# First layer norm's scaling moved from VectorE to ScalarE, with a shift from GpSimd, and a second multiplication in the late-query spread

**Profile.** One profiled execution on the slowest core, in us unless ns is written; L12 is line 12 of the kernel. 1 busy time (PEld: TensorE's weight loads), 2 busy tenths in 40 slices (PEclk: granted clock), 3 DMA queues, 4 the chain that ended last, 5 costly groups with the idle time before them and its releaser, 6 DMA issues.

```text
span 480.5 us, 9238 instructions
## 1 busy us (share of the span) xinstructions
PE 454.4 (95%) x3048; PEld 318.1 (66%) x3078; DVE 342.3 (71%) x806; ACT 259.4 (54%) x489; POOL 353.2 (74%) x393
## 2 busy tenths in 40 slices
PE   3488999999999999999999899999999999999997
PEld 3445677666776667766667576666666666666685
DVE  4668988889988898888788546556565656665422
ACT  8452777677777777767677663332323232333231
POOL 4743888897988778887678978686868685958353
PEclk9799999999999999999999899999999999999999
DMA  7456424343443323333330040405050505050501
GB/s 217 143 156 198 124 91 128 108 127 99 124 131 99 122 92 100 123 113 112 90 90 16 5 175 1 177 1 198 0 201 0 199 1 199 1 198 1 198 1 44
DMA packets 37127, 50.45 MB, mean 105 GB/s; under 512 B 5208, under 2 KB 29816, under 8 KB 36056
## 3 DMA queue, kind: packets, MB, share of 16 engines
q1 hardware_dynamic: 35624, 47.37, 30.3%
q10 hardware_dynamic: 1456, 2.49, 1.7%
HBM read 38.30 MB, written 10.63 MB: 102 GB/s over the span
## 4 chain that ended last, share of the span: by engine, by line
PE 85%; DVE 9%; issue 2%; POOL 2%; DMA 1%; ACT 0%; SPq 0%; DVEq 0%; ACTq 0%
PE ps_b L1248 13%; PE ps_s L1104 9%; PE ps_o L1158 9%; PE ps_s L1051 8%; PE ps_s L1053 8%; PE ps_s L1052 8%; PE ps_s L1138 5%; PE ps_s L1102 5%; DVE mx L868 4%; PE ps_s L1142 3%; DVE xn L783 1%; PE ps_t L1171 1%; PE ps_a L1202 1%; POOL ex L564 1%; PE ps_t L1186 1%
## 5 line engine op out<-in xcount | busy, mean ns | idle before, releaser
L868 DVE TENSOR_REDUCE mx<-ps_s 128x2 f32<-128x512 f32 (+1 forms) x192 | 125.8, 683 | 25.6 <-PE ps_s L1104 23.7
L675 ACT ACTIVATE probs<-ps_s 128x512 f32<-128x512 f32 x192 | 108.5, 594 | 44.2 <-PE ps_s L1138 26.6
L583 POOL TENSOR_TENSOR v_ones<-v_ones,k_apart 128x512 f32<-128x512 f32 x64 | 84.6, 1326 | 46.6 <-DVE v_ones L1004 45.9
L742 ACT ACTIVATE turned<-ps_s 128x512 f32<-128x512 f32 x80 | 47.9, 599 | 103.6 <-PE ps_s L1053 103.6
L1004 DVE TENSOR_TENSOR v_ones<-turned,ps_s 128x512 f32<-128x512 f32 x80 | 54.6, 683 | 63.6 <-PE ps_s L1053 47.3
L1104 PE MATMUL ps_s<-k_apart,q_all 96*128 96x512 f32 x192 | 95.3, 515 | 1.3 <-DVE mx L868 0.8
L541 POOL TENSOR_SCALAR_AFFINE_SELECT probs<-probs 128x512 f32<-128x512 f32 (+1 forms) x96 | 75.4, 796 | 26.6 <-ACT probs L675 26.0
L1248 PE MATMUL ps_b<-v_ones,wd_sb 128*128 128x512 f32 (+1 forms) x160 | 73.0, 565 | 0.0
L1158 PE MATMUL ps_o<-probs,v_ones 128*32 128x128 f32 (+1 forms) x1024 | 52.2, 333 | 1.4 <-POOL probs L541 1.4
L494 POOL TENSOR_SCALAR q_late<-q_all,own 104x512 fp32r<-104x512 f32 x32 | 50.3, 1580 | 3.8 <-DMA q_all<-mT 3.8
L1102 PE MATMUL ps_s<-mask_q,ident_b 128*128 128x256 bf16 (+1 forms) x162 | 49.3, 304 | 2.8 <-issue 1.6
(11 more groups left out here) (177 smaller groups left out, 854.4 us busy)
## 6 DMA issues: line engine op xcount, KB each, us to landing
k_apart<-comb_rows SPq DMA_DIRECT2D x8, 2048.0 KB, 7.4
qk_rows<-hilo SPq DMA_DIRECT2D x32, 256.0 KB, 2.3
k_apart<-qk_rows SPq DMA_DIRECT2D x188, 32.0 KB
q_all<-qk_rows SPq DMA_DIRECT2D x45, 128.0 KB, 2.9
k_late<-qk_rows SPq DMA_DIRECT2D x48, 64.0 KB, 2.0
out<-x_all SPq DMA_DIRECT2D x7, 256.0 KB, 2.4
wmod_sb<-in_wgu ACTq DMA_DIRECT2D x5, 256.0 KB, 3.0
q_all<-mT SPq DMA_DIRECT2D x64, 8.0 KB
```

Source lines behind the costliest of these rows:

```text
L583: g.tensor_tensor(h, h, w.rearrange("i (t e p) -> i e t p", t=T, e=E)[:, k - NSH], ALU.mult).then_inc(hid_weighed, 1)
L675: s.activation(probs[u][:, 512 * half:512 * half + 512], ps_s[2 + r % 2][:, :], ACT.Exp, scale=SCALE).then_inc(exp_done, 1)
L868: v.reduce_max(mx[:, 1 if heads == 2 else 0, NG * a + head:NG * a + head + heads], ps_s[r % 2][:, :].rearrange("p (g q) -> p g q", g=heads ...
```

**Starting point.**

| | before |
|---|---|
| median of 3 runs | 483.26 us |
| profiled execution: its own time | 483.07 us |
| its span in the profile | 480.5 us |
| PE busy | 454.4 us, 95% |
| PEld busy | 318.1 us, 66% |
| DVE busy | 342.3 us, 71% |
| ACT busy | 259.4 us, 54% |
| POOL busy | 353.2 us, 74% |
| granted TensorE clock, mean | 0.989 of full speed |
| DVE busy in 48 to 258 us | 185.71 of 210 us |
| ACT busy in 48 to 258 us | 155.16 of 210 us |
| POOL busy in 48 to 258 us | 172.08 of 210 us |
| PE busy in 48 to 258 us | 207.09 of 210 us |
| late queries made by GpSimd (L494) | 32 instructions, 50.3 us, 1580 ns each |

**Reference program.**

```python
mod = (_silu(L0_c) @ L0_wmod).reshape(16, 6, 1, -1)
sa, ca, ga, sb, cb, gb = (mod[:, k] for k in range(6))
ga = (2 * (ga >= 0) - 1) * jnp.maximum(jnp.abs(ga), 0.25)      # gb in the same way
h = _layernorm(x) * (1 + ca) + sa                              # (x - m) / sqrt(v + 1e-5)
Q, K, V = rope(heads(h @ Wq)), rope(heads(h @ Wk)), heads(h @ Wv)
attn = softmax(where(causal, Q @ K.T / sqrt(8), -inf))
x = x + ga * ((attn @ V).merged() @ Wo)
h = _layernorm(x) * (1 + cb) + sb
y = sum over the 2 best of 8 experts of comb[n, e] * (silu(h @ Wg[e].T) * (h @ Wu[e].T)) @ Wd[e].T
return x + gb * (y + shared_experts(h))
```

**Patch.** For every sequence after the first, the two instructions `(x - mean) * rstd` on VectorE become two ScalarE activations `x * rstd + shift`. GpSimd makes the shift, `-mean * rstd`, right after `rstd`, in two further instructions on 128x2 elements, and `stats` of the next sequence now waits for the shift instead of `rstd`. ScalarE runs the new stage with the key -7.60 + 16 n, which for the sequences in full flow lies between `late_act.0` (8.04 modulo 16) and `on_copy` (8.45 modulo 16), and for sequence 1 between `h1_high` of sequence 0 (0.95) and `clear_k.1` (10.83). In the second part, GpSimd's instruction that spreads the late queries has a second multiplication, by 1.0. The first sequence is scaled on VectorE as before.

```diff
--- before.py
+++ after.py
@@ -68,12 +68,12 @@
         exp.10 61.11, exp.11 63.13, values.2 64.71, values.3 64.72, values.4 66.30, o_turn 70.12,
         on_turn 73.04, wo 74.13""",
     "act": """
-        h1 0.00, h1_high 0.95, hi 11.15, v_copy 12.93, m_copy 44.19, late_act.1 49.01, aexp.0 50.95,
+        norm -7.60, h1 0.00, h1_high 0.95, hi 11.15, v_copy 12.93, m_copy 44.19, late_act.1 49.01, aexp.0 50.95,
         aexp.1 51.10, aexp.2 51.66, aexp.3 52.04, aexp.4 54.74, aexp.5 55.61, late_act.0 56.04,
         aexp.6 56.66, aexp.7 56.78, aexp.8 60.27, aexp.9 60.53, aexp.10 60.99, aexp.11 61.83, o_copy 67.23,
         on_copy 72.45""",
     "dve": """
-        stats 0.00, norm 13.84, h1_low 17.07, rope.0 24.42, rope.1 28.58, dmax.0 46.11, dmax.1 46.19,
+        stats 0.00, h1_low 17.07, rope.0 24.42, rope.1 28.58, dmax.0 46.11, dmax.1 46.19,
         dmax.2 47.66, dmax.3 47.71, dmax.4 47.91, dmax.5 48.75, dmax.6 49.71, dmax.7 55.07, dmax.8 56.56,
         dmax.9 57.52, dmax.10 61.08, dmax.11 61.24, neg 61.40, onorm 89.90, gated 93.68""",
     "pool": """
@@ -194,6 +194,7 @@
         mv1 = sb("mv1", [P, NT, 2])
         ve1 = sb("ve1", [P, NT])
         rstd1 = sb("rstd1", [P, NT])
+        shift1 = sb("shift1", [P, NT])
         xn1 = sb("xn1", [P, NT, D])
         h1T = sb("h1T", [P, S])
         h1_hi = sb("h1_hi", [P, S], F32R)
@@ -282,6 +283,7 @@
             sem("wqk_hi_done"), sem("wqk_lo_done"), sem("h1_hi_done"), sem("h1_lo_done"))
         w_loaded, route_consts = sem("w_loaded"), sem("route_consts")
 
+        ln1_mean, ln1_shift = sem("ln1_mean"), sem("ln1_shift")
         ln1_stats, ln1_mv, ln1_var, ln1_rstd, xn1_ready = (
             sem("ln1_stats"), sem("ln1_mv"), sem("ln1_var"), sem("ln1_rstd"), sem("xn1_ready"))
         xT1_ready, h1_copied, qk_ready, v_ready = sem("xT1_ready"), sem("h1_copied"), sem("qk_ready"), sem("v_ready")
@@ -452,6 +454,10 @@
                 if b > 0:
                     pool.wait_ge(xn1_ready, NT * b)
                 variance_power(b, mv1, ve1, rstd1, ln1_mv, ln1_var, ln1_rstd)
+                pool.wait_ge(ln1_rstd, b + 1)
+                g.tensor_tensor(ve1[:, :], mv1[:, :, 0], rstd1[:, :], ALU.mult).then_inc(ln1_mean, 1)
+                pool.wait_ge(ln1_mean, b + 1)
+                g.tensor_scalar(shift1[:, :], ve1[:, :], -1.0, 1.0, ALU.mult, ALU.mult).then_inc(ln1_shift, 1)
 
             link(g.memset(ident[:, :], 0.0))
             link(g.affine_select(out=ident[:, :], in_=ident[:, :], compare_op=ALU.not_equal, fill=1.0,
@@ -492,7 +498,7 @@
                 if b >= NL:
                     pool.wait_ge(exp_scores, NR * (b - NL + 1))
                 g.tensor_scalar(q_late[b % NL][0:KM, :, g2, :], q_all[b % NQ][0:KM, :, P:S].bitcast(F32),
-                                own[0:KM, g2:g2 + 1], None, ALU.mult).then_inc(late_odd, 1)
+                                own[0:KM, g2:g2 + 1], 1.0, ALU.mult, ALU.mult).then_inc(late_odd, 1)
 
             def ones_v(_, n):
                 pool.wait_ge(v_clear[n], 1)
@@ -614,6 +620,13 @@
                 return s.activation(dst, src, ACT.Identity, scale=mod[:, b, which:which + 1],
                                     bias=mod[:, b, which + 1:which + 2])
 
+            def norm(b):
+                act.wait_ge(ln1_shift, b + 1)
+                act.wait_ge(xT1_ready, b)
+                for t in range(NT):
+                    s.activation(xn1[:, t, :], x_all[:, NT * b + t, :], ACT.Identity, scale=rstd1[:, t:t + 1],
+                                 bias=shift1[:, t:t + 1]).then_inc(xn1_ready, 1)
+
             def h1(b):
                 if b == 0:
                     act.wait_ge(mod_stored, 1)
@@ -756,8 +769,8 @@
                     s.activation(gy[:, S * j:S * j + S], y, ACT.Copy,
                                  scale=gb[:, 2 * i + j:2 * i + j + 1]).then_inc(y_copied, 1)
 
...
+                        "on_copy": on_copy, "h2": h2, "h2hi": h2_high, "silu": silu_of, "y_copy": y_copy}, {("norm", 0)})
 
         @block.vector
         def _(dve):
@@ -789,14 +802,12 @@
                 else:
                     dve.wait_ge(x_early if b < 4 else x_rest, 16)
                     dve.wait_ge(xn1_ready, NT * b)
-                    dve.wait_ge(ln1_rstd, b)
+                    dve.wait_ge(ln1_shift, b)
                 layer_stats(b, NT, NT * b, st1, mv1, ln1_stats, ln1_mv)
 
-            def norm(b):
-                dve.wait_ge(ln1_rstd, b + 1)
-                if b > 0:
-                    dve.wait_ge(xT1_ready, b)
-                normalised(NT, NT * b, mv1, rstd1, xn1, xn1_ready)
+            def norm_first():
+                dve.wait_ge(ln1_rstd, 1)
+                normalised(NT, 0, mv1, rstd1, xn1, xn1_ready)
 
             def magnitude(raw, minus, sign, out_, done):
                 link(v.tensor_scalar(sign, raw, 0.0, 2.0, ALU.is_ge, ALU.mult))
@@ -812,7 +823,7 @@
             stats(0)
             dve.wait_ge(cT_ready, 1)
             v.tensor_copy(cT[:, :], ps_o[:, 0:B]).then_inc(cT_copied, 1)
-            norm(0)
+            norm_first()
             dve.wait_ge(qkv_loaded, 16 * 2)
             pairs = wqkv_sb[:, 0:2 * D].rearrange("p (n o) -> p n o", o=2)
             swapped = wturn_sb[:, :].rearrange("p (n o) -> p n o", o=2)
@@ -1012,9 +1023,9 @@
                     v.tensor_tensor(tiles, turned_y.rearrange("p (t d) -> p t d", d=D), tiles, ALU.add
                                     ).then_inc(out_ready, 1)
 
-            run("dve", {"gate_sizes": gate_sizes, "h1_low": h1_low, "stats": stats, "norm": norm, "rope": rope_turn, "dmax": row_max, "neg": neg,
+            run("dve", {"gate_sizes": gate_sizes, "h1_low": h1_low, "stats": stats, "rope": rope_turn, "dmax": row_max, "neg": neg,
                         "onorm": onorm, "gated": gated_of, "stats2": stats2, "norm2": norm2, "route": route,
-                        "comb_copy": comb_copy, "h2lo": h2_low, "hid": hidden, "final": final}, {("stats", 0), ("norm", 0)})
+                        "comb_copy": comb_copy, "h2lo": h2_low, "hid": hidden, "final": final}, {("stats", 0)})
 
         @block.tensor
         def _(pe):
```

More of the change, by code:

```diff
@@ L757, in y_copy @@
                                  scale=gb[:, 2 * i + j:2 * i + j + 1]).then_inc(y_copied, 1)
-            run("act", {"clear_k": clear_k, "clear_v": clear_v, "load_down": load_down, "get_first": get_first, "w_load": w_load, "w_high": w_high, "h1": h1, "h1_high": h1_high, "v_copy": v_copy, "hi": hi, "m_copy": m_copy, "aexp": exp, "late_act": late_by_act, "o_copy": o_copy,
-                        "on_copy": on_copy, "h2": h2, "h2hi": h2_high, "silu": silu_of, "y_copy": y_copy})
+            run("act", {"norm": norm, "clear_k": clear_k, "clear_v": clear_v, "load_down": load_down, "get_first": get_first, "w_load": w_load, "w_high": w_high, "h1": h1, "h1_high": h1_high, "v_copy": v_copy, "hi": hi, "m_copy": m_copy, "aexp": exp, "late_act": late_by_act, "o_copy": o_copy,
+                        "on_copy": on_copy, "h2": h2, "h2hi": h2_high, "silu": silu_of, "y_copy": y_copy}, {("norm", 0)})
         @block.vector
```

**After the run.** Slower: a run takes 1.8% more time than it did.

The changed kernel takes 492.06 us (median of 4 runs, 491.08 to 494.35), the kernel before beside it 483.56 us. The ratio is 1.0177 with a 95% interval of 1.0137 to 1.0218: about 8.5 us slower.

The account below looks back on a forecast made before the run. VectorE was taken to set the pace at the row maxima. Gain 0.8 us less 0.45 us on ScalarE, net 0.35 us for 15 sequences: 483.3 - 5.2 + 1.2 (start), about 479.3 us, range 474 to 484.5 us.

Parts of the forecast that it names:

- VectorE sets the pace behind its scaling: Attention part, row maxima after the scaling pair: VectorE limits; removing the pair frees about 1.6 us, counted as 0.8 us per sequence.
- VectorE stands still behind GpSimd in the scaling: Scaling pair before the maxima: takes 1.67 us on VectorE, which waits while GpSimd's subtraction runs beside it until 220.72 us.
- ScalarE's pair costs 0.5 us: Two activations of 257 ns before the copy feeding the output projection: 0.28 us of slack, 0.45 us charged per sequence.
- The start costs 1.2 us: First sequences: ScalarE waits for sequence 1's shift before a 3.62 us clearing; first high part 0.8 to 1.5 us later.
- GpSimd's shift is off the path: GpSimd's two new instructions add some 0.6 us per sequence, claimed to delay nothing that limits the kernel.
- The second multiplication counts as nothing: GpSimd's late-query spread: no effect on time claimed, since late queries are ready long before use.
- The strongest way to the other side: ScalarE's 0.5 us delays projection, exponentials, late scores fully; VectorE's freed time lies under TensorE's work: 487 us; slower had 0.18.

**Why the prediction was wrong.**

The prediction was 479.3 us, 4 us faster; measured were 492.06 us, 8.5 us slower. **The main cause is the place that ScalarE's new work got in its fixed order.** With nothing changed but that place, moved behind the copies of the values for every sequence, the kernel took 482.44 us in place of 492.06 us. Point by point:

- **VectorE sets the pace behind its scaling, and its relief brings 0.8 us per sequence: wrong, and this turned the sign.** With the scaling left out on every engine, the time from sequence to sequence fell only from 14.84 us to 14.72 us, and the kernel by about 1.8 us in place of 12 us (ratios to before of 0.9931 with it left out and the faster spread, and 0.9968 with the faster spread alone). I had seen 1.67 us of scaling and six row maxima, 4.09 us, back to back and taken VectorE for the limit. But TensorE spends 1.07 us on values just then, and with the scaling gone VectorE's waits for TensorE's scores grew from 11.7 us to 24.4 us over 140 us, by nearly the 12.8 us that its scalings had taken there. The time freed turned into waiting.
- **VectorE stands still behind GpSimd in the scaling: borne out.** In the kernel before, the second scaling of a pair ran from 219.47 to 220.80 us, 1.33 us, while a GpSimd subtraction ran from 219.44 to 220.72 us; the first of the pair took 0.41 us, and single scalings took from 333 to 1710 ns. The Trainium skill, SBUF — State Buffer, section "Who interferes with whom", says that VectorE's `tensor_scalar` can enter a mode that shares a pair of ports with GpSimd, under an exclusive lock for the whole instruction; the trace agrees. But a long instruction is worth its length only if something waits for it.
- **ScalarE's pair costs 0.5 us, of which 0.45 us are paid: the mechanism was right, the size low.** The activation took 483 ns, the pair 0.87 us. The 257 ns came from a copy of the same shape without per-partition operands; the modulation, which has both, took 564 ns for twice the elements and was the row to start from: the copy of 128x256 took 375 ns, 118 ns more than that of 128x128, so an estimate from these rows is 564 - 118 = 446 ns. The Trainium skill, ScalarE: Activation LUTs, section "What ACT_TABLE_LOAD costs", gives 186 ns plus 0.833 ns an element, and about 93 ns more for each such operand. An estimate from that page for 128 elements and two operands is 479 ns, and the trace agrees. In the kernel, TensorE's weight load for the projection waited 0.55 us per sequence for the copy behind the pair, and the interval grew from 14.8 us to 15.37 us. With sequences 3 to 15 scaled behind the value copies it was 14.77 us and the kernel 6.5 us faster. It is not that one copy alone that has no slack: with these scalings just behind the copy instead of just before it, the kernel took 491.32 us, and the late scores waited 0.5 us per sequence for the exponentials.
- **The start costs 1.2 us, since ScalarE's scaling of sequence 1 delays a clearing of 3.62 us and with it the first high part: too small by 3.3 us, and by another path.** The cost came from sequence 2: ScalarE waited 3.38 us for its shift, with the first sequence's query and key loads behind it. They left 2.8 us late, the first scores came 3.6 us late, and after 3.77 us of idle time TensorE's granted clock was 0.63 of full speed for the next 4 us, between its levels of 1.2 and 2.4 GHz. The first copied maxima came 5.0 us late, of which 0.5 us lay ahead of all changed work (ScalarE's first modulation started at 9.35 us in place of 8.88 us), so the change cost 4.5 us there. Sequence 2's scaling put behind the loads and one clearing brought 4.5 us by itself, and the first scores at 30.46 us in place of 30.45 us before. The first high part did come later, 9.16 us behind the first modulation in place of 8.61 us, but not because of ScalarE: with the scaling of every sequence behind the copies of the values it was still 9.14 us, and ScalarE waited 4.50 us for GpSimd there. GpSimd's shift stands ahead of the addition that ScalarE waited for.
- **GpSimd's shift is off the path: right for the steady part, wrong at the start.** Its two instructions took 0.39 us (197 and 193 ns), and with them in place the interval from sequence to sequence went back to 14.77 us once ScalarE's order was mended. At the start they delayed the first high part by 0.55 us, and the shift was what ScalarE waited for with the loads behind it.
- **The second multiplication counts as nothing: nearly right in time, wrong on the instruction.** It went from 1573 to 702 ns; alone it brought 0.3%, at the edge of what was measured (0.1 to 3.0 us).
- **The strongest way to the other side was what happened, though slower had a chance of only 0.18.** It had ScalarE's pair delaying projection, exponentials and late scores in full and VectorE's time under TensorE's own work, for 487 us. By my own numbers it should have read 492.0 us (483.3 + 15 x 0.5 + 1.2). That this is the measured time is luck: the start cost 3.3 us more, and the faster spread and VectorE's relief gave some back.

What stays open: which stretch of TensorE's stream holds the interval at 14.72 us, whether the faster spread brings 0 or 3 us, and how much of the late start is the lower clock's; no run took them apart.

**What to carry to other kernels.**

Before moving work off an engine, ask of the engine it leaves what would wait less, and look whether another engine is busy in the same stretch: back-to-back rows show a dense engine, not a limiting one. For the engine it goes to, its mean load says little (ScalarE had 155 of 210 us): the place must be just ahead of a wait for something else, and between that place and the next such wait every instruction is delayed. Where an engine also issues transfers, list what its order puts behind a new wait, once for the steady part and once for the first sequences; the price of an instruction is taken from a row with the same kinds of operands, not only the same shape.

**What the runs showed of the hardware.**

- A GpSimd `tensor_scalar` from one multiplication by a per-partition operand took 1573 ns for 104x512 elements; with a second multiplication by 1.0 in the same instruction it took 702 ns. More arithmetic in the instruction more than halved it. A GpSimd `tensor_tensor` on 128x512 elements took 1.28 us.
- After 3.77 us without a matmul, TensorE's granted clock in the stretch of 34 to 38 us was 0.63; with only the scalings of sequences 3 to 15 moved it was 0.60 there, after 3.28 us. With 1.63 us of idle time before its first scores (the kernel before) it stayed at 1.00. One matmul of the slow stretch took 0.99 us where 0.48 us is usual.
- Issuing four key loads from ScalarE took 1.67 us in the kernel before, 3.20 us in the changed one and 2.29 us with sequence 2's scaling behind the loads. SyncE was issuing during part of it before and after; what made it slower was not tried.
